# Down weights of a quantised feed-forward made as two exact parts by GpSimd from split scale tables

## The diff under test

The float16 scales, 11 rows of 512, are loaded at the beginning and split once by GpSimd into a bfloat16 part and a bfloat16 rest, which are written to DRAM and read back broadcast over the partitions as `gsh` and `gsl`. The first is loaded where `gsc` was; the second, in the space of `wtmp`, is loaded after attention, first of that group of loads. GpSimd multiplies the whole numbers by each table and so makes `Wdh` and `Wdl` directly; ScalarE's copy is gone. Some semaphores are merged.

```diff
@@ buffers
-    gsc = sb(ctx, "gsc", [P, FM, D], F16)
+    gsh = sb(ctx, "gsh", [P, FM, D], BF16)
+    scales_dram = nc.dram_tensor("scales", (FM, 2, D), BF16, kind="Internal").ap()
+    scale_parts = sb(idx, "scale_parts", [FM, 2, D], BF16)
-    wtmp = [sb(ffn, f"wtmp{i}", [P, D]) for i in range(2)]
+    gsl = sb(ffn, "gsl", [P, FM, D], BF16)
@@ end of the index stage, each engine
         eng.wait_ge(sem("zeros"), 16)
+        eng.wait_ge(sem("scales"), 16)
@@ tensor_down
-            pe.wait_ge(sem("weight_lo"), m + 1)
+            pe.wait_ge(sem("down_weight"), m + 1)
@@ ScalarE, store_zeros
             act.dma_start(zeros_dram, z16[:]).then_inc(sem("zeros"), 16)
+            act.wait_ge(sem("scale_parts"), 2)
+            act.dma_start(scales_dram, scale_parts[:]).then_inc(sem("scales"), 16)
@@ ScalarE, feed-forward
-        def weight_hi(m):
-            act.wait_ge(sem("weight"), m + 1)
-            act.activation(Wdh[:, m, :], wtmp[m % 2][:], ACT.Copy).then_inc(sem("weight_hi"), 1)
...
-            weight_hi(s)
@@ gpsimd_index
+        pool.wait_ge(sem("scales16"), 16)
+        scales16, low, high = scale_parts[:, 0].bitcast(F16), scale_parts[:, 0], scale_parts[:, 1]
+        pool.tensor_copy(high, scales16).then_inc(sem("scale_parts"), 1)
+        pool.wait_ge(sem("scale_parts"), 1)
+        pool.tensor_tensor(low, scales16, high, ALU.subtract).then_inc(sem("scale_parts"), 1)
@@ gpsimd_ffn
-        def weight(m):
+        def down_weight(m):
             if m == 0:
-                pool.wait_ge(sem("gsc"), 16)
-            if m >= 2:
-                pool.wait_ge(sem("weight_lo"), m - 1)
-            pool.tensor_tensor(wtmp[m % 2][:], ints[:, m, 2, :], gsc[:, m, :], ALU.mult).then_inc(sem("weight"), 1)
-
-
-        def weight_lo(m):
-            pool.wait_ge(sem("weight_hi"), m + 1)
-            pool.tensor_tensor(Wdl[:, m, :], wtmp[m % 2][:], Wdh[:, m, :].bitcast(F32), ALU.subtract).then_inc(sem("weight_lo"), 1)
+                pool.wait_ge(sem("down_scales"), 32)
+            pool.tensor_tensor(Wdh[:, m, :], ints[:, m, 2, :], gsh[:, m, :], ALU.mult)
+            pool.tensor_tensor(Wdl[:, m, :], ints[:, m, 2, :], gsl[:, m, :], ALU.mult).then_inc(sem("down_weight"), 1)
...
         for m in range(FM):
-            if m + 1 < FM:
-                weight(m + 1)
-            weight_lo(m)
+            down_weight(m)
             if m in LORA_ADDS:
                 lora_add(LORA_ADDS.index(m))
@@ SyncE
         sync.dma_start(zpack[:], a["zpack"]).then_inc(sem("zraw"), 16)
+        sync.dma_start(scale_parts[:, 0].bitcast(F16), a["gsc"]).then_inc(sem("scales16"), 16)
...
-        sync.dma_start(gsc[:], a["gsc"].partition_broadcast(P)).then_inc(sem("gsc"), 16)
+        sync.wait_ge(sem("scales"), 16)
+        sync.dma_start(gsh[:], scales_dram[:, 1].partition_broadcast(P)).then_inc(sem("down_scales"), 16)
         attention_done(sync)
+        sync.dma_start(gsl[:], scales_dram[:, 0].partition_broadcast(P)).then_inc(sem("down_scales"), 16)
         sync.dma_start(kones[96:100], a["kones"]).then_inc(sem("tables2"), 16)
         sync.dma_start(la[:], a["lora_A"]).then_inc(sem("lora"), 16)
         sync.dma_start(lb[:], a["lora_BT"]).then_inc(sem("lora"), 16)
```

More of the change, by code:

```diff
@@ L705, in column_norm @@
                 pe.wait_ge(sem("norm_sums"), 3)
-                pe.wait_ge(sem("ones"), 1)
+                pe.wait_ge(sem("fills"), 1)
                 pe.wait_ge(sem("qlo"), G * (NT - 1) + QBANKS.index(NORMB) + 1)
@@ L776, in row_maxima @@
                 pe.wait_ge(sem("ks"), 96)
-                pe.wait_ge(sem("ks_zero"), 1)
+                pe.wait_ge(sem("fills"), 2)
                 pe.wait_ge(sem("qlo"), G * (NT - 1) + 1)
@@ L1169, in key_ones @@
             act.wait_ge(sem("tables2"), 48)
-            act.wait_ge(sem("ks_zero"), 1)
+            act.wait_ge(sem("fills"), 2)
             act.activation(ks[96:100], kones[96:100].unsqueeze(1).broadcast_to([4, UNIT, 2, S]),
@@ L1205, in v_parts @@
             act.wait_ge(sem("v_ps"), 1)
-            act.wait_ge(sem("v32_ones"), 1)
+            act.wait_ge(sem("fills"), 3)
             act.activation(v32[:, :, :, 0:HD], PS[:, VB, 0:S].rearrange("p (b h d) -> p b h d", b=2, d=HD),
@@ L1857, in lora_add @@
             pool.tensor_tensor(Wf[:, k, :], Wf[:, k, :], sq[:, k, :], ALU.add).then_inc(sem("effW"), 1)
-        pool.memset(ones[:], 1.0).then_inc(sem("ones"), 1)
-        weight(0)
-        pool.memset(ks[0:96].bitcast(F32), 0.0).then_inc(sem("ks_zero"), 1)
+        pool.memset(ones[:], 1.0).then_inc(sem("fills"), 1)
+        pool.memset(ks[0:96].bitcast(F32), 0.0).then_inc(sem("fills"), 1)
         for m in range(FM):
-            if m + 1 < FM:
-                weight(m + 1)
-            weight_lo(m)
+            down_weight(m)
             if m in LORA_ADDS:
@@ L1879, in gpsimd_gqa @@
         pool.memset(v32[:, :, :, HD + 1:32], 0.0)
-        pool.memset(v32[:, :, :, HD:HD + 1], 1.0).then_inc(sem("v32_ones"), 1)
+        pool.memset(v32[:, :, :, HD:HD + 1], 1.0).then_inc(sem("fills"), 1)
         pool.wait_ge(sem("ccol"), 1)
@@ L1884, in gpsimd_gqa @@
         pool.wait_ge(sem("ccol"), 2)
-        pool.wait_ge(sem("lora_mag"), 16)
+        pool.wait_ge(sem("gqa_tables"), 32)
         pool.tensor_tensor(ccol[:], ccol[:], mag[:], ALU.mult).then_inc(sem("ccol"), 1)
@@ L1894, in gpsimd_gqa @@
             pool.tensor_tensor(wol[:, k, :], wo[:, k, :], woh[:, k, :].bitcast(F32), ALU.subtract).then_inc(sem("wo_lo"), 1)
-        pool.wait_ge(sem("gqa_tables"), 16)
         for t in range(NT):
@@ L2016, in sync_ffn @@
         sync.dma_start(Wf[:], rows_of(a["ffnWT"])).then_inc(sem("lora_W"), 16)
-        sync.dma_start(mag[:], a["mag"]).then_inc(sem("lora_mag"), 16)
+        sync.dma_start(mag[:], a["mag"]).then_inc(sem("gqa_tables"), 16)
         sync.dma_start(wq[:], rows_of(a["wqkv"])[:, :, 0:D]).then_inc(sem("wqkv"), 16)
@@ L2032, in stack_keys @@
         def stack_keys():
-            sync.wait_ge(sem("ks_zero"), 1)
+            sync.wait_ge(sem("fills"), 2)
             sync.wait_ge(sem("khi"), NT)
```

## The computation

```python
# per core: x is [256, 512], float32
x = layernorm(x + mla_attention_with_topk_indexer(x))   # 32 heads, top 128 of 256
# feed-forward with 4-bit weights, groups of 128 along K, INTER = 1376:
#   W = (q - (z + 1)) * scale[group]        scales are float16
Wg, Wu, Wd = dequant(gate), dequant(up), dequant(down)
x = layernorm(x + (silu(x @ Wg) * (x @ Wu)) @ Wd)       # rounded to float16
x = layernorm(x + grouped_query_attention(x))
effW = W + lora_B @ lora_A                              # rank 32
x = layernorm(x @ effW.T / norm_rows(effW) * magnitude + x)
```

## The kernel as it stood

| what | value |
|---|---|
| time, median of 3 runs | 302.42 us (301.72 to 302.57) |
| span of the profiled execution, slowest core | 301.9 us |
| spans of the 8 cores | 295.7 to 301.9 us |
| mean granted TensorE clock by core | 0.977 to 0.994 |
| busy: TensorE, VectorE, ScalarE, GpSimd | 90%, 67%, 53%, 43% |

### Profiler output for the unedited kernel

How to read it: one execution, slowest core, us unless ns; L and a number is a source line. 1 busy time by engine, 2 the same in 40 slices (tenths; PEclk the granted TensorE clock), 3 DMA queues, 4 the chain that set the end, 5 groups by cost and what they waited for, 6 DMA issues and landing times.

```text
span 301.9 us, 4933 instructions; the slowest of 8 cores (295.7 to 301.9 us)
## 1 busy us (share of the span) xinstructions
PE 270.7 (90%) x1666; PEld 205.4 (68%) x1666; DVE 202.3 (67%) x532; ACT 160.8 (53%) x400; POOL 129.8 (43%) x117
## 2 busy tenths in 40 slices
PE   0999999796999999999998988998889989999983
PEld 0998989585696969677665754565667977646462
DVE  0005788989799998999663558775765259933664
ACT  1013457594765657564674347778772206886310
POOL 0001026983736354553242067775773027990001
PEclk9999999798699999999999999999999988999999
DMA  6999959949546929375400019400000790000001
GB/s 167 315 305 356 224 186 313 289 139 320 204 132 211 287 101 299 86 224 179 173 0 2 0 34 335 174 1 2 0 0 2 113 138 14 5 2 2 0 0 69
DMA packets 20504, 40.82 MB, mean 135 GB/s; under 512 B 2106, under 2 KB 9051, under 8 KB 19840
## 3 DMA queue, kind: packets, MB, share of 16 engines
q1 hardware_dynamic: 19716, 39.66, 43.3%
q10 hardware_dynamic: 764, 0.85, 1.7%
HBM read 37.92 MB, written 0.56 MB: 127 GB/s over the span
## 4 chain that ended last, share of the span: by engine, by line
PE 57%; DVE 17%; ACT 9%; issue 6%; POOL 5%; DMA 4%; SPq 1%; DVEq 0%; POOLq 0%; ACTq 0%
PE PS L399 5%; PE PS L528 5%; PE PS L473 4%; PE PS L463 4%; PE PS L558 3%; PE PS L830 3%; PE PS L543 2%; PE PS L413 2%; PE PS L785 2%; PE PS L815 2%; DMA wkw_i<-in_wkw_i 2%; DMA qs<-qlo 2%; DVE gmax L1664 2%; ACT prob L1073 2%; PE PS L576 2%
## 5 line engine op out<-in xcount | busy, mean ns | idle before, releaser
L1817 POOL TENSOR_TENSOR prob<-prob,rsum 128x512 f32<-128x512 f32 (+1 forms) x16 | 25.5, 1596 | 37.6 <-DVE rsum L1506 37.5
L1073 ACT ACTIVATE prob<-prob,nmax 128x128 f32<-128x128 f32 (+1 forms) x64 | 28.3, 444 | 10.7 <-DVE nmax L1499 10.6
L528 PE MATMUL PS<-kT,qT 128*128 128x128 f32 (+1 forms) x128 | 24.7, 336 | 3.7 <-DVE nmax L1499 2.3
L528 PEld LDWEIGHTS PS<-kT,qT 128*128 128x128 f32 x128 | 19.3, 191 | 11.1 <-issue 9.9
L1808 POOL TENSOR_TENSOR qT<-r 64x512 f32<-64x512 f32 x16 | 20.5, 1279 | 14.8 <-DVE r L1487 13.6
L1081 ACT ACTIVATE pT<-PS 128x512 f32<-128x512 f32 (+1 forms) x16 | 13.0, 811 | 22.4 <-PE PS L543 22.3
L678 PE MATMUL PS<-x1h,ints 128*128 128x256 f16 x80 | 19.1, 276 | 5.2 <-DVE gate L1606 2.5
L1664 DVE TENSOR_REDUCE gmax<-PS 128x2 f32<-128x512 f32 x32 | 20.0, 682 | 4.7 <-PE PS L785 4.6
L1773 POOL TENSOR_TENSOR rstd<-stat,minus_half 128x1 f32<-128x1 f32 x8 | 4.4, 552 | 38.4 <-DVE stat L1387 38.4
L1499 DVE CUSTOM_DVE_ANT_0 prob<-PS,mask 128x128 f32<-128x128 f32 (+1 forms) x64 | 19.0, 352 | 1.3 <-PE PS L528 1.0
L1850 POOL TENSOR_TENSOR Wdl<-wtmp,Wdh 128x512 fp32r<-128x512 f32 x11 | 14.1, 1279 | 12.2 <-ACT Wdh L1129 12.2
(11 more groups left out here) (229 smaller groups left out, 783.4 us busy)
## 6 DMA issues: line engine op xcount, KB each, us to landing
wt_o<-in_o_w SPq DMA_DIRECT2D x8, 1024.0 KB, 8.0
zrep<-zeros SPq DMA_DIRECT2D x11, 384.0 KB, 5.6
ints<-in_qpack SPq DMA_DIRECT2D x11, 384.0 KB, 6.7
wq_i<-in_wq_i SPq DMA_DIRECT2D x4, 1024.0 KB, 14.6
wt_qn<-in_qnT SPq DMA_DIRECT2D x8, 512.0 KB, 7.6
wt_pe<-in_q_pe_w SPq DMA_DIRECT2D x8, 256.0 KB, 8.7
gsc<-in_gsc SPq DMA_DIRECT2D x1, 1408.0 KB, 10.2
wt_k<-in_wkT SPq DMA_DIRECT2D x8, 128.0 KB, 8.0
```

The source lines that it names most:

```text
L528: m = pe.matmul(bank[:, h, 0:nk], qT[c % 3][:, h, j * P:(j + 1) * P], keys, start=True, stop=True)
L1073: ins = act.activation(p, p, ACT.Exp, bias=nmax[i % 3][:, h:h + 1], scale=-1.0, accum_out=psum_[i % 3][:, h:h + 1])
L1817: pool.tensor_tensor(p, p, rsum[i % 3][:].unsqueeze(2).broadcast_to([P, HC, nk]), ALU.mult).then_inc(sem("prob"), 1)
```

## Expected

The prediction took the feed-forward's chain of waits, about 177 to 227 us, as what counts. From 302.4 us it took 2.0 for the copies and added 0.8 for the table load: 301.2 us, range 299.4 to 303.2.

## Timing with the edit

New time over old: 1.0318, so slower.

The changed kernel takes 312.79 us (311.55 to 333.77, 4 runs) against 302.31 us: ratio 1.0318, 95% interval 1.0279 to 1.0356, slower. The profiled execution took 311.55 us, with spans of 305.4 to 310.2 us.

What follows compares the result with a forecast made beforehand.

Steps and rivals of the forecast that it cites:

- The gain: Feed-forward, about 177 to 227 us: ScalarE copies leave the chain of waits; four sum to 2.3 us, counted as 2.0 us.
- nothing is won in the low-rank steps: Low-rank steps, such as 191.09 to 194.25 us: the chain runs through TensorE's low-rank product, not the copy; no gain.
- GpSimd's shorter tail gives nothing beyond the shift: End of feed-forward: GpSimd's tail up to 227.4 us shortens, but the variance is ready only at 227.36 us; no extra gain.
- the price of the load: After attention, about 177 us: the 1.4 MB low table loads in 3.5 to 4 us ahead of the low-rank operands; 0.8 us charged.
- The neighbours' rate: Low table's load after attention: priced at the 350 to 400 GB/s that most of that stretch showed, giving 3.5 to 4 us.
- strongest way to the other side: Table load: 1 KB rows halve the rate, operands and first down weights come 4 us late, 304 us; slower given 0.19.

## Review

### Why the prediction was wrong

**The main cause.** The second scale table, 1.4 MB broadcast to 128 partitions, has to be loaded after attention and takes 13.7 us (median of the cores); the low-rank operands queue behind it and the down weights wait for it. Without that load, both parts of the weights made from the first table, the kernel took 300.47 us; with it 312.79 us.

**The gain came out near the forecast.** The prediction took the ScalarE copies off the chain for 2.0 us. With the second table's load left out, the kernel was 1.8 us faster than before. The feed-forward stage itself (on one core, from GpSimd's first memset after attention to its first `rstd`, the reciprocal root of the layer norm) shrank from 50.4 to 47.7 us, 0.7 us more than forecast, and later stages lost 0.7 us in the mean of the cores; that the total came so near is in part luck. The prediction's step that nothing is won in the low-rank steps agrees with the chain: without the table it runs from 186 to 196 us through the low-rank products, at the same 4 us a step. So does its step that GpSimd's shorter tail gives nothing beyond the shift: `rstd` waited 2.67 us for the variance.

**The step that failed is the price of the load.** The prediction saw the load, its place ahead of the low-rank operands and after attention, and what would wait for it. It priced the transfer at the 350 to 400 GB/s of its neighbours, 3.5 to 4 us, had the operands land at 184.5 to 185 us and charged 0.8 us. In fact the load moved 98 to 154 GB/s with the DMA engines 96 to 99% busy, the operands landed at 191.5 us and the first down weight began at 189.9 us, not 183.5. The first low-rank product, 6.6 us after attention without the table, came 15.6 us after it: 9.0 us late (medians of the cores). The neighbours' rate was also read a little high: its seven slices were 269 to 408 GB/s, 341 in the mean. And a closer row stood on the page of the kernel before: the old scale table, `gsc`, the same 1408 KB broadcast from 11 KB, landed 10.2 us after its issue (8.1 to 13.0 us over the cores). That load ran under attention beside others, and core 0 moved 2.7 MB from 138 to 152 us, so its landing time was long though the rate was not low; it is the landing time that the operands and weights have to wait for. The prediction had named slow 1 KB rows as its strongest way to the other side, with half the rate and 304 us. The rate was a third. The 1 KB rows alone were 4 us of the time: with whole blocks of 11 KB the kernel took 308.67 us. And the sum had no term for the clock.

**Why the load is slow: three things, taken apart.** The pattern of the source was varied, while the bytes and the load's place in the queue were kept. In each pair of cores (0 and 1, 2 and 3, ...) the one whose attention ended first also had its table landed in fewer microseconds from the issue, in all 20 pairs of the five kernels below, one profile each (each core's time counts from its own start; with the table behind the operands it was so in two pairs of four, and in the other two the ends of attention were under 0.4 us apart). Medians of the four first and the four second cores, us from issue to landing:

| source of the 1.4 MB | first of the pair | second of the pair |
|---|---|---|
| 1 KB pieces of one shared 11 KB, spread over 22 KB (the change) | 13.3 | 13.9 |
| 11 KB pieces, the same shared 11 KB in one block | 8.8 | 10.7 |
| 11 KB pieces, a shared input of 11 KB | 7.7 | 10.2 |
| 1 KB pieces, places of their own | 7.0 | 10.3 |
| 11 KB pieces, places of their own | 6.1 | 10.4 |

The last line, first column, is about what the prediction assumed. On the first cores small pieces alone cost 0.9 us, a source shared by all partitions alone 2.7 us (1.6 us for the shared input), both together 7.2 us, which is twice their sum. On the second cores either alone changes nothing much: they need some 10 us with every other pattern, and 13.9 us with both. The first scale table, loaded under attention, shows the pieces too: its median landing was 15.9 us in 1 KB pieces and 11.5 us as a whole block. So no layout brought the time down to 301 us; with whole blocks it was 308.67 us, and with whole pieces from separate places 309.65 us in a single run. That a pair shares something is read from this order alone; no run here loaded on one core of a pair only. The Trainium skill, "HBM Reference", section "Specifications (TRN2)", states that the two cores of a pair share the bandwidth of their memory, some 358 GB/s each when both stream. The order of the landings fits a shared memory, and doesn't prove it. By the figure of "HBM Reference" in the Trainium skill the table's transfer would be an estimated 4 us beside a partner (1.44 MB at 358 GB/s). The landings of the second cores don't bear this size out; they took some 10 us. On core 1, with whole pieces from separate places, the queue moved 236 to 353 GB/s from 180 us to the landing at about 187.4 us, 2.3 MB in all, more than the table and the operands. So loads behind it got ahead, and some part of the table came late. Which part, this profile doesn't say.

**The clock was missing from the sum.** TensorE's clock fell while it idled for 9 us, and it began again at the lower level, 1.2 GHz: granted 0.50 from 188 to 196 us and 0.70 to 200. The first two low-rank matmuls took 2.07 instead of 1.12 us, and from their start to the first down product it took 5.3 instead of 3.4 us: 1.9 us on top of the wait. The Trainium skill, "TensorE: Matmul & The Clock Gate", section "Part 1: The HAM clock gate (the "warmup" mystery)", states these two levels and that an idle TensorE falls to the lower; the trace agrees, with 0.50 granted and matmuls at nearly twice their time.

**The account.** By the medians of the cores: 9.0 us of waiting, 1.9 us at the lower clock and 0.2 us more make the stage 11.1 us longer than without the table (58.75 against 47.69). The metric goes by the slowest core: there, on core 0, the stage was 59.4 us, 11.7 us longer, and the parts before and after it were 0.9 us shorter, so that the profiled spans differ by 310.2 - 299.4 = 10.8 us. The timed medians differ by 12.3 us. The 1.5 us between the two is spread among the runs of a kernel: the profiled runs took 311.55 us with the table, against its median of 312.79, and 300.76 us without it, against 300.47. Against the 12.3 us stand the 1.8 us won.

**Order is no cure.** With the two low-rank operands put ahead of the table the product was in time, but the first down product waited 7.9 us for weights and the kernel took 313.0 us. The table's place has two customers, the low-rank product 6.6 us after the end of attention and the first down product 10.0 us after it.

### What to carry to other kernels

An exact split into two tables doubles the bytes of a broadcast table; where the second copy only fits once another stage has freed its space, its landing time is a term of the critical path, and it must be compared with the first use of everything queued behind it. Don't price a load at the rate of its neighbours: look for a row of the same shape, which here landed after 10.2 us, at the size of its pieces, at how many partitions read the same bytes, and at all cores rather than at the one on the page. When TensorE is the engine that waits, its clock is a term too: the wait of 9 us here cost 11.

### What the runs showed of the hardware that I had not expected

- Broadcasting the same 11 KB to 128 partitions in 1 KB pieces ran at 98 to 154 GB/s with the DMA engines 96 to 99% busy; the same pieces from separate places landed in 7.0 us instead of 13.3, and one whole block shared in 8.8 (first cores of the pairs).
- The two cores of a pair differ: 6.1 us for the first and 10.4 us for the second for the same load in whole pieces from separate places (medians of four, one profile), with attention ends 1.2 to 3.4 us apart, each by its core's own time.
- Part of the gain went again later: from the first `rstd` after the feed-forward to the end the cores took 74.0 us in the mean before and 74.7 us without the second table. TensorE's granted clock from 240 to 250 us was below 1.00 on two cores in each (0.87 and 0.83 against 0.83 and 0.83), so it doesn't explain this for all; it stays open.
